# A pairwise-interaction tower: part of the products with batch on partitions and summed on ScalarE and VectorE

### What does this kernel compute?

```python
e = jnp.stack([tbl_0[ids[:, 0]], ..., tbl_31[ids[:, 31]]], axis=1)      # 2048 x 32 x 64
xi, xj = e[:, idx_i, :], e[:, idx_j, :]                                 # all i < j
z = jnp.sum(jnp.einsum('bpd,pde->bpe', xi, W) * xj, axis=-1)            # 2048 x 496
h = jnp.concatenate([z, dense_ctx], axis=1)
h = jnp.maximum(h @ W_top1 + b_top1, 0.0)                               # 512 -> 512
h = jnp.maximum(h @ W_top2 + b_top2, 0.0)                               # 512 -> 256
y = h @ W_top3                                                          # 256 -> 1
```

### Which lines change?

The first four pairs are kept with samples on partitions, as they were gathered (`kept`). The 48 steps of a block that join them with the other twelve pairs are replaced by cross steps: one for each of these twelve pairs and each 128 samples. There the samples of pair n are the stationary operand, and the matrices, transposed, are the 512 moving columns; the result has samples on partitions and eight features' 64 numbers in each of two banks. VectorE multiplies both banks by `kept` into `cprods`, and the 16 sums of 64 numbers are taken along the free dimension: ten on ScalarE (a copy in place with `accum_out`, one instruction each) and six on VectorE (one `tensor_reduce`). They land in `cz`, which TensorE transposes: half of it into `z_sum` and half into a fourth chunk by way of `side`. The other steps, called near, stay as they were, except those inside the pairs: now four 64x64 matmuls on the four quarters of TensorE are one step, whose second operand (`mixed`) is copied together by four DMAs inside SBUF. A block has 76 near steps, 38 rounds and 19 bursts, where it had 124, 62 and 31, and 12 cross steps for each 128 samples. `x` has one buffer instead of two, released pair by pair. The order of near and cross steps, turns and layer pieces comes from `schedule`, a model in the program run ahead of time, which puts pieces of the layers also directly before a burst's rounds.

```diff
+KEPT = 4
+KEPT_COLS = KEPT * P
+SEGS = 2 * 2 * KEPT
+ACT_SEGS = 10
+CROSSES = [(PAIRS - KEPT) * s for s in SUBS]
...
+NEAR, GROUP = [], []
 for n in range(1, PAIRS):
-    STEPS += [(m, n) for m in reversed(range(n))]
-    if n % 4 == 3:
-        STEPS.append((None, n // 4))
-OWN = [m is None for m, n in STEPS]
-USED = [q + sum(OWN[:q]) for q in range(len(STEPS) + 1)]
...
+NEARS = len(NEAR)
+OWN_AT = [NEAR.index((None, g)) for g in range(4)]
+STEPS = [NEARS + c for c in CROSSES]
...
+CSLOTS = 3
...
+def schedule():
...
+    reduce = (64 * (SEGS - ACT_SEGS) + 150) / 960
...
+        for i in range(STEPS[t]):
+            ready = len(turned) - t * PAIRS
+            can_near = near < NEARS and ready > GROUP[near]
+            can_far = far < CROSSES[t] and ready > KEPT + far // SUBS[t]
+            due = far * (NEARS - 7) < (near - 7) * CROSSES[t]
+            while not (can_near or can_far) or not can_near and near < NEARS \
+                    and (near < 7 or pe > landed[len(turned)] + 1):
+                flush((t, i, 0))
+                turn((t, i, 1))
+                ready += 1
+                can_near = near < NEARS and ready > GROUP[near]
+                can_far = far < CROSSES[t] and ready > KEPT + far // SUBS[t]
+            u = len(left_done)
+            if u >= RING:
+                pe = max(pe, left_done[u - RING])
+            if can_near and not (can_far and due):
+                here.append(near)
+                if NEAR[near][0] is None:
+                    for n in range(4 * NEAR[near][1], 4 * NEAR[near][1] + 4):
+                        last[n] = i
...
+                dve = max(dve, pe + 0.2) + (2 * WIDE[t] + 150) / 960
+            else:
+                here.append(NEARS + far)
+                last[KEPT + far // SUBS[t]] = i
+                far += 1
+                pe += 0.853
+                k = len(acc_done)
+                if waiting == CSLOTS:
+                    dve += waiting * reduce
+                    waiting = 0
+                if k >= CSLOTS:
+                    dve = max(dve, acc_done[k - CSLOTS])
+                dve = max(dve, pe + 0.2) + 1.22
+                act = max(act, dve + 0.1) + 0.25 * ACT_SEGS
+                acc_done.append(act)
+                left_done.append(dve)
+                waiting += 1
+            if here[-1] < NEARS:
+                left_done.append(dve)
+            if here[-1] >= NEARS or near % BURST:
...
...
+        w = sb("w", CHUNK_COL[-1])
+        x = sb("x", PAIRS * BANK)
+        kept = [sb(f"kept{v}", BANK // P * KEPT_COLS) for v in range(2)]
         raw = sb("raw", RAWS * BANK)
+        mixed = sb("mixed", 2 * BANK)
...
+            def mix(t, g):
+                sp.wait_ge(x_ready, t * PAIRS + 4 * g + 4)
+                if t or g:
+                    sp.wait_ge(prods_ready, NEAR_DONE[t if g else t - 1][OWN_AT[g - 1]])
+                for rows, a, k, of in ((low, 0, 0, high), (high, 0, 1, low), (high, 1, 2, high), (low, 1, 3, low)):
+                    sp.dma_start(mixed[rows, a * BANK:a * BANK + WIDE[t]],
+                                 x_pair(t, 4 * g + k, of)).then_inc(mixed_in, 16)
...
+                    r = raw_number(t * PAIRS + n)
+                    if n == 0 and t >= 2:
+                        pool.wait_ge(prods_ready, FAR_DONE[t - 2][-1])
+                    elif n >= KEPT and r >= RAWS:
+                        pool.wait_ge(x_turned, raw_pair(r - RAWS) + 1)
                     pool.sem_inc(slot_free, 1)
...
+            def near(t, p):
+                (m, n), c, wide, u = NEAR[p], NEAR_COL[p], WIDE[t], NEAR_DONE[t][p] - 1
+                if p == 0 or GROUP[p] > GROUP[p - 1]:
+                    if t == 0:
+                        pe.wait_ge(w_in[GROUP[p] - 1], 16)
+                    pe.wait_ge(x_ready, t * PAIRS + GROUP[p])
+                if u >= RING:
+                    pe.wait_ge(prods_ready, u - RING + 1)
                 if m is None:
                     pe.wait_ge(x_ready, t * PAIRS + 4 * n + 4)
-                    if u + 1 >= RING:
-                        pe.wait_ge(prods_ready, u + 2 - RING)
-                    for a in range(2):
-                        cols = slice(c + a * D, c + (a + 1) * D)
-                        up = nc.tensor.matmul(left_bank(u, a, wide, high), w[low, cols],
-                                              x_pair(t, 4 * n + a, low), start=True, stop=True)
-                        down = nc.tensor.matmul(left_bank(u + 1, a, wide, low), w[high, cols],
-                                                x_pair(t, 4 * n + 2 + a, high), start=True, stop=True)
-                    up.then_inc(left_ready, 1)
-                    down.then_inc(left_ready, 1)
+                    nc.tensor.matmul(left_bank(u, 0, wide, low), w[low, c:c + D],
+                                     x_pair(t, 4 * n, low), start=True, stop=True)
+                    nc.tensor.matmul(left_bank(u, 0, wide, high), w[high, c + D:c + P],
+                                     x_pair(t, 4 * n + 1, high), start=True, stop=True)
+                    nc.tensor.matmul(left_bank(u, 1, wide, high), w[low, c + D:c + P],
+                                     x_pair(t, 4 * n + 2, low), start=True, stop=True)
+                    nc.tensor.matmul(left_bank(u, 1, wide, low), w[high, c:c + D],
+                                     x_pair(t, 4 * n + 3, high), start=True, stop=True).then_inc(left_ready, 1)
                     return
-                if m == n - 1:
-                    if t == 0:
-                        pe.wait_ge(w_in[n - 1], 16)
-                    pe.wait_ge(x_ready, t * PAIRS + m + 1)
-                if u >= RING:
-                    pe.wait_ge(prods_ready, u - RING + 1)
                 nc.tensor.matmul(left_bank(u, 0, wide), w[low, c:c + P], x_pair(t, m, low), start=True, stop=True)
                 nc.tensor.matmul(left_bank(u, 1, wide), w[high, c:c + P], x_pair(t, m, high),
                                  start=True, stop=True).then_inc(left_ready, 1)
+            def cross(t, k):
+                (n, s), u = far_of(t, k), FAR_DONE[t][k] - 1
+                c = CROSS_COL[n]
+                if s == 0:
+                    if t == 0:
+                        pe.wait_ge(w_in[n - 1], 16)
+                    pe.wait_ge(x_ready, t * PAIRS + n + 1)
+                if u >= RING:
+                    pe.wait_ge(prods_ready, u - RING + 1)
+                cols = slice(n * BANK + s * P, n * BANK + (s + 1) * P)
+                nc.tensor.matmul(left_bank(u, 0, BANK), x[low, cols], w[low, c:c + KEPT_COLS], start=True, stop=True)
+                nc.tensor.matmul(left_bank(u, 1, BANK), x[high, cols], w[high, c:c + KEPT_COLS],
+                                 start=True, stop=True).then_inc(left_ready, 1)
...
             def reduce(t, r):
                 c, s = chunk_of(r)
-                if s == 0 and t * CHUNKS + c >= 1:
-                    pe.wait_ge(z_ready, t * CHUNKS + c)
-                pe.wait_ge(prods_ready, t * USES + USED[2 * r + 2])
+                if s == 0 and t * SUMMED + c >= 1:
+                    pe.wait_ge(z_ready, t * SUMMED + c)
+                if c == 2 and s == 0:
+                    pe.wait_ge(act_summed, CSTART[t] + (8 - KEPT) * SUBS[t])
+                    pe.wait_ge(dve_summed, CSTART[t] + (8 - KEPT) * SUBS[t])
+                    for v in range(SUBS[t]):
+                        cols = slice(v * P, (v + 1) * P)
+                        nc.tensor.matmul(z_sum[:, cols], cz[:, cols], ident[:, :], start=(v == 0), stop=False)
+                pe.wait_ge(prods_ready, NEAR_DONE[t][2 * r + 1])
                 for g in range(4):
-                    moving = prods_both(t * len(STEPS) + 2 * r + g // 2, WIDE[t])[:, g % 2, :]
+                    moving = prods_both(t * NEARS + 2 * r + g // 2, WIDE[t])[:, g % 2, :]
                     last = nc.tensor.matmul(z_sum[32 * g:32 * g + 32, 0:WIDE[t]],
                                             sel[:, 30 - 2 * s:62 - 2 * s], moving,
-                                            start=(s == 0), stop=(s == CHUNK_ROUNDS[c] - 1))
+                                            start=(s == 0 and c < 2), stop=(s == CHUNK_ROUNDS[c] - 1))
                 last.then_inc(prods_summed, 1)
...
+            def fourth(t):
+                side_free()
+                pe.wait_ge(act_summed, CSTART[t + 1])
+                pe.wait_ge(dve_summed, CSTART[t + 1])
+                for v in range(SUBS[t]):
+                    last = nc.tensor.transpose(side[:, v * P:(v + 1) * P],
+                                               cz[:, BANK + v * P:BANK + (v + 1) * P], ident[:, :])
+                last.then_inc(fourth_turned, 1)
...
             def take_x(g):
                 t, n = divmod(g, PAIRS)
                 act.wait_ge(x_turned, g + 1)
-                if t >= 2:
-                    act.wait_ge(prods_ready, (t - 1) * USES)
+                if t >= 1:
+                    act.wait_ge(prods_ready, USED[t - 1][n])
```

(218 more changed lines are left out.)

335 lines of the change are left out of this document (215 added, 120 removed).

### What did one profiled run look like?

How to read it: one execution, slowest core, us unless ns; L and a number is a source line. 1 busy time by engine, 2 the same in 40 slices (tenths; PEclk the granted TensorE clock), 3 DMA queues, 4 the chain that set the end, 5 groups by cost and what they waited for, 6 DMA issues and landing times.

```text
span 900.3 us, 13468 instructions
## 1 busy us (share of the span) xinstructions
PE 870.6 (97%) x5556; PEld 344.3 (38%) x5556; DVE 608.4 (68%) x640; ACT 78.9 (9%) x151; POOL 483.6 (54%) x516
## 2 busy tenths in 40 slices
PE   4999999999999999999999999999999999999999
PEld 2666444444433333333333333333323333333333
DVE  1666767677786776867677676766667766667860
ACT  1100110100000101010001110000010100000002
POOL 6677777777777777777347777777307100000000
PEclk9999999999999999999999999999999999999999
DMA  4651111111111111111001111111001000000000
GB/s 144 212 166 29 27 27 28 25 27 28 27 27 27 27 27 27 27 27 27 15 15 27 27 27 27 27 27 27 13 2 27 10 1 1 1 1 2 1 1 0
DMA packets 20839, 27.87 MB, mean 31 GB/s; under 512 B 9301, under 2 KB 10359, under 8 KB 20650
## 3 DMA queue, kind: packets, MB, share of 16 engines
q0 software_dynamic: 16384, 16.81, 8.2%
q1 hardware_dynamic: 4106, 10.11, 3.4%
q10 hardware_dynamic: 288, 0.10, 0.0%
HBM read 26.97 MB, written 0.01 MB: 30 GB/s over the span
## 4 chain that ended last, share of the span: by engine, by line
PE 93%; DVE 4%; issue 2%; DMA 1%; POOL 1%; ACT 0%; DVEq 0%; POOLq 0%
PE left L312 47%; PE z_sum L323 26%; PE side L335 6%; PE side L286 4%; PE left L299 3%; PE side L340 3%; DVE prods L494 3%; DVE prods L488 1%; PE left L335 1%; PE left L313 1%; PE side L345 1%; POOL raw L271 1%; DMA raw<-in_tbl,idx 0%; PE left L340 0%; PE left L301 0%
## 5 line engine op out<-in xcount | busy, mean ns | idle before, releaser
L494 DVE TENSOR_TENSOR prods<-left,x 128x1024 f32<-128x1024 f32 (+2 forms) x600 | 569.1, 1004 | 241.1 <-PE left L313 222.5
L271 POOL DMA_INDIRECT raw<-in_tbl,idx x512 | 483.4, 944 | 219.4 <-issue 150.2
L312 PE MATMUL left<-x,w 64*128 64x512 f32 (+2 forms) x1200 | 474.2, 527 | 6.8 <-DVE prods L488 2.6
L313 PE MATMUL left<-x,w 64*128 64x512 f32 (+2 forms) x1200 | 474.4, 527 | 0.0
L312 PEld LDWEIGHTS left<-x,w 64*128 64x128 f32 x1200 | 196.3, 188 | 233.6 <-issue 127.7
L323 PE MATMUL z_sum<-prods,sel 128*32 128x512 f32 (+2 forms) x2480 | 245.8, 514 | 0.0
L313 PEld LDWEIGHTS left<-x,w 64*128 64x128 f32 x1200 | 196.3, 188 | 0.0
L323 PEld LDWEIGHTS z_sum<-prods,sel 128*32 128x32 f32 x2480 | 63.6, 109 | 159.8 <-issue 85.2
L418 ACT COPY x<-side 128x512 f32<-128x512 f32 (+2 forms) x80 | 40.1, 501 | 355.5 <-PE side L286 345.2
L286 PE MATMUL side<-ident,raw 128*128 128x128 f32 x256 | 46.1, 293 | 14.0 <-DMA raw<-in_tbl,idx 12.9
L488 DVE TENSOR_TENSOR prods<-left,x 64x1024 f32<-64x1024 f32 (+2 forms) x40 | 40.3, 1008 | 24.7 <-PE left L301 24.1
(11 more groups left out here) (19 smaller groups left out, 55.6 us busy)
## 6 DMA issues: line engine op xcount, KB each, us to landing
raw<-in_tbl,idx POOLq DMA_INDIRECT x512, 2.4
w<-in_w_pairs SPq DMA_DIRECT2D x2, 768.0 KB, 4.4
w<-in_w_pairs SPq DMA_DIRECT2D x2, 512.0 KB, 3.3
w<-in_w_pairs SPq DMA_DIRECT2D x1, 1024.0 KB
w<-in_w_top SPq DMA_DIRECT2D x1, 1024.0 KB
w<-in_w_pairs SPq DMA_DIRECT2D x1, 896.0 KB, 4.3
w<-in_w_pairs SPq DMA_DIRECT2D x1, 832.0 KB, 4.1
w<-in_w_pairs SPq DMA_DIRECT2D x1, 640.0 KB
```

Source lines behind the costliest of these rows:

```text
L271: pool.indirect_dma_start(raw[:, c:c + D], None, tables[2 * n + h], bass.IndirectOffsetOnAxis(ap=idx[:, i:i + 1], axis=0),).then_inc(gathe ...
L312: nc.tensor.matmul(left_bank(u, 0, wide), w[low, c:c + P], x_pair(t, m, low), start=True, stop=True)
L313: nc.tensor.matmul(left_bank(u, 1, wide), w[high, c:c + P], x_pair(t, m, high), start=True, stop=True).then_inc(left_ready, 1)
L494: nc.vector.tensor_tensor(prods_both(step, wide), left_both(u, wide), by.rearrange("p (a n) -> p a n", a=1).to_broadcast([P, 2, wide]), AL ...
```

### How fast was the old version?

| | |
|---|---|
| median of 3 runs | 902.63 us (902.59 to 903.19) |
| the profiled execution's own time | 902.08 us |
| its span in the trace | 900.3 us |
| TensorE matmul busy | 870.6 us, 97% |
| VectorE busy | 608.4 us, 68% |
| ScalarE busy | 78.9 us, 9% |
| GpSimd busy | 483.6 us, 54% |
| chain of waits that ended last | PE 93%, DVE 4% |
| granted TensorE clock | 1.00 |

### What was expected?

TensorE, busy 870.6 of 900.3 us, was taken as the bound; 95 and 16 us saved less 8 added gave 103 less, or 800 us, and about 20 us of waits made 820, 8 times in 10 between 790 and 868.

### Did it help?

Run time went down by 5.1%.

The changed kernel takes 857.08 us (853.0 to 859.05), the kernel before 902.91 us beside it: a ratio of 0.9485 with a 95% interval of 0.9449 to 0.9521, or 46 us less. The profiled execution took 853.0 us, 4 us under the median, and its span is 851.2 us.

The account below looks back on a forecast made before the run.

Parts of the forecast that it names:

- TensorE's own work: On TensorE: 95 us of rounds and 16 us of products inside pairs saved, 8 us added, 103 us less.
- the price of the waits: Between VectorE and TensorE: about 20 us of the gain lost in waits, with only three steps of slack.
- the cross steps: On VectorE: a cross step costs about 1.6 us against 0.94 on TensorE, so waits take about 20 us.
- VectorE's load: On VectorE: 192 added reductions at 0.46 us, 88 us in all, bring it from 608.4 to 696 us, near 87%.
- a turned pair can stand behind some of these sums: In ScalarE's queue: a turned pair may wait behind sums; no size given, ScalarE's work was said to fit.
- The strongest way to the other side: On ScalarE: accumulator readout doubles short instructions to about 0.43 us, busy about 900 us, time about 930; slower had chance 0.13.
- the prediction's main sum: On ScalarE: 1,920 copies of 64 columns at 213 ns, 409 us, with its other work 488 us, which fits.

### Why was the prediction right about the direction and short on the losses?

The prediction was 820 us, between 790 and 868; the kernel takes 857. It went down as forecast, but the gain is 46 us and not 83.

**The main cause of the gain**: TensorE bounds the kernel, and it sums fewer products: its rounds of reduction take 151.4 us instead of 245.8, and four 64x64 matmuls at once take 18.9 us for the products inside the pairs instead of 31.9. With the new transposes and matmuls from `cz` (7.4 us) TensorE's own work falls by about 100 us; the prediction had 103. In the last block, once VectorE is made fast enough in both kernels by halving its products, the difference is 202.9 − 175.4 = 27.5 us. As the five blocks hold 2,048 samples, four times this is 110 us, an estimate for the whole. So this step held.

**The main cause of the shortfall**: the step that failed is the price of the waits, 20 us in the prediction. They took more than half of the removed work, and in the long blocks not for the reason given. That reason was the cross steps: 1.6 us each on VectorE, reduction included, against 0.94 on TensorE, with VectorE at 696 us in all.

- In the 512-sample blocks the reductions on VectorE cost next to nothing. With five sixths of them left out the kernel takes 856.5 us for 857.1, and with ScalarE's sums thinned as well these blocks still take 188 to 197 us. The reductions lie where VectorE waits for TensorE. (VectorE's load was also less than forecast, 666.4 us: its products inside the pairs, one where there were two, fell from 40.3 to 20.1 us, which the sum left out.)
- What holds TensorE there is the beat of VectorE's products, near and cross alike: one every 1.13 us, where TensorE makes a step in 0.86 us and has three buffers. The rounds were the time in which VectorE caught up. With 19 bursts of rounds instead of 31 for the same number of steps, a run between two of them has 6.5 steps instead of 4, and all beyond the first few go at VectorE's beat. With the products halved, the changed kernel's last block falls from 190.7 to 175.4 us, that of the kernel before only from 206.3 to 202.9. So the change raised this loss from 3.4 to 15.3 us in a block of 512, and 12 of its 27 us went that way. The Trainium skill, TensorEngine Tiling (Array Packing), section PSUM Bottleneck, says that tiling makes TensorE faster but not the emptying of PSUM, which may then become the bound. Here TensorE gained by dropping rounds and not by faster steps, but the traces agree that the emptying then sets the pace: 1.13 us against 0.86.
- In the blocks of 128 and 384 samples almost nothing was gained: 3.6 us. Part of it is ScalarE's queue, which the prediction named ("a turned pair can stand behind some of these sums") but gave no price. With one of its ten sums per cross step left, the second block ends 10 us earlier, and the kernel takes 840.9 us. Another part is the arrival of the rows: with half the gathers replaced by cheaper plain DMAs the kernel takes 846.9 us, and in its trace the second block ends 4.9 us earlier. Together these blocks hold 512 samples, so 27 us could have been gained as in the last block; 3.6 were, and the two runs account for 10 and 5, if these do not overlap. In the second block TensorE also ran at half its clock for 13.6 us, of which it was busy 11.7 us; at the full clock this work would take half as long, so by estimate 5.8 us were lost there, in part the same us as behind ScalarE's queue. No run separates this share, and the rest and the 2.9 us lost behind the last product were not taken apart.

**The strongest way to the other side did not come about.** It was that reading out the accumulator doubles each sum to 0.43 us, so that ScalarE is busy 900 us and the kernel takes 930. Reading the accumulator out is an instruction of its own, of 187 ns, but it overlaps the sums: one sum comes every 0.24 us, ten of a cross step in 2.4 us, and ScalarE ends at 543.8 us, 64% of the span. The 488 us of the prediction's main sum were a tenth low.

**Behind the wall another stands.** With the products halved in the changed kernel, the two middle blocks became no shorter than 186 and 192 us, since the gathers on GpSimd, one every 1.25 us, then make up 43% of the chain, and the gaps between them most of another 16%. So with half the products the kernel gets 34 us shorter, to 822.9 us, and not the 46 us of three long blocks at 15.3.

### What carries over to other kernels?

When a producer on TensorE has a short ring of buffers and its consumer is slower per step, the other work between the steps is what hides the difference. Taking that work away, or bundling it less often, lengthens the runs, and the gain has to be worked out from the run: some (steps − buffers) of it go at the consumer's pace, the others at the producer's; the consumer's total busy time says little. Here this comes out high: (6.5 − 3) x 0.27 us x 19 runs are 18 us of a 512-sample block where 15.3 were measured, and (4 − 3) x 0.27 x 31 are 8.4 where 3.4 were. A queue that does two kinds of work (sums nobody awaits, and copies that free a shared bank) is likely to need the urgent kind first, above all where its work comes in clusters; no run here tried another order, only fewer sums.

### What did the runs show of the hardware that was not expected?

A held step hardly shows as idle time of TensorE. In the last 512-sample block TensorE is busy for 188.7 of 190.6 us in the changed kernel, and for 175.0 of 175.5 with the products halved, where it does the same work. The same steps (the near ones, L489) are 74.6 and 69.8 us of this busy time, groups of the respective stretches:

```profile
L489 PE MATMUL left<-x,w 64*128 64x512 f32 x142 | 74.6, 617 | 0.4
```

```profile
L489 PE MATMUL left<-x,w 64*128 64x512 f32 x142 | 69.8, 593 | 0.0
```

The granted clock fell to half, the lower of its two levels (1.2 of 2.4 GHz), for a few microseconds several times in the 384-sample block of the changed kernel, and not once within the span of the kernel before. Windows of the changed kernel (window and its length; busy time of PE, PEld, DVE, ACT, POOL; granted clock; DMA share; GB/s):

```profile
94.50:97.90 3.40, 3.40 (x18) 1.01 (x20) 1.01 (x2) 0.48 (x1) 2.49 (x3) 0.51 0.12 29
108.20:115.00 6.80, 4.89 (x15) 2.71 (x17) 2.30 (x3) 5.74 (x46) 5.28 (x6) 0.50 0.13 29
128.70:132.10 3.40, 3.40 (x16) 1.10 (x17) 2.79 (x3) 0.00 (x0) 2.48 (x4) 0.50 0.11 25
```

The second begins within the 4.8 us in which TensorE stood idle behind ScalarE's sums. At the lower level a matmul of 384 columns took 0.63 us in the chain at 111.92 us, and 0.32 us later at the full one, so such a wait can cost more than its own length. The four executions of the changed kernel go the same way: 853.0 us at a mean granted clock of 0.990, 859.05 at 0.984.
